# The last attention steps: who normalises the first feed-forward rows, and in what order TensorE takes the first gate

**Trace summary.** The page is one execution under the profiler, slowest core; times in us unless marked ns, Lnnn a source line. Parts: engine busy times, 40 slices in busy tenths (PEclk is TensorE's granted clock), DMA queues, the critical chain, the costliest instruction groups (busy, mean ns, idle before and its releaser), DMA issues.

```text
span 922.7 us, 20331 instructions
## 1 busy us (share of the span) xinstructions
PE 886.3 (96%) x6822; PEld 709.0 (77%) x6822; DVE 714.4 (77%) x1881; ACT 620.3 (67%) x1126; POOL 534.2 (58%) x501
## 2 busy tenths in 40 slices
PE   7889999999999999999999999999889999999997
PEld 6667777777777877778777767777568888888886
DVE  6877777667767767867776678999489999889984
ACT  3677777777777777777767777787755555555542
POOL 3987966876776786777769557875112222222222
PEclk9999999999999999999999999999999999999999
DMA  5676425243443433434244243600000000000000
GB/s 178 181 220 198 127 52 147 85 102 96 102 128 74 122 104 72 127 100 121 63 122 118 49 133 94 168 22 2 2 0 13 18 21 19 17 17 18 18 18 28
DMA packets 50412, 76.11 MB, mean 82 GB/s; under 512 B 5072, under 2 KB 21840, under 8 KB 50320
## 3 DMA queue, kind: packets, MB, share of 16 engines
q1 hardware_dynamic: 50192, 74.80, 29.8%
q10 hardware_dynamic: 128, 0.13, 0.1%
HBM read 45.16 MB, written 29.36 MB: 81 GB/s over the span
## 4 chain that ended last, share of the span: by engine, by line
PE 80%; issue 6%; ACT 6%; DVE 4%; POOL 2%; DMA 2%; SPq 1%; DVEq 0%; ACTq 0%
PE psum L1304 25%; PE psum L1451 12%; PE psum L1405 11%; PE psum L1689 9%; PE psum L1672 4%; PE psum L1674 4%; PE psum L1673 4%; PE psum L1326 3%; PE psum L1366 3%; ACT att L802 2%; DVE att L1163 2%; PE psum L1332 1%; PE psum L1343 1%; ACT att L809 1%; ACT att L753 1%
## 5 line engine op out<-in xcount | busy, mean ns | idle before, releaser
L1163 DVE CUSTOM_DVE_ANT_0 att<-psum,att 128x512 f32<-128x512 f32 x512 | 341.4, 686 | 142.6 <-PE psum L1405 140.8
L646 POOL TENSOR_TENSOR att<-att,neg_max 128x512 f32<-128x512 f32 x308 | 322.5, 1058 | 162.8 <-DVE neg_max L1163 160.5
L1304 PE MATMUL psum<-ident,att 128*128 128x128 f32 x2576 | 377.7, 274 | 19.8 <-ACT att L802 8.0
L802 ACT ACTIVATE att<-psum 128x512 f32<-128x512 f32 x512 | 297.9, 599 | 116.2 <-PE psum L1304 112.0
L1304 PEld LDWEIGHTS psum<-ident,att 128*128 128x128 f32 x2576 | 308.3, 140 | 87.3 <-ACT att L802 30.2
L1405 PE MATMUL psum<-stack 128*128 128x512 f32 x512 | 248.4, 486 | 3.4 <-DVE neg_max L1163 2.6
L727 POOL TENSOR_TENSOR att<-att 128x704 f32<-128x704 f32 x32 | 61.9, 1933 | 163.0 <-DVE att L1282 163.0
L809 ACT ACTIVATE att<-att,neg_max 128x512 f32<-128x512 f32 x204 | 147.2, 722 | 4.7 <-DVE neg_max L1163 4.7
L1405 PEld LDWEIGHTS psum<-stack 128*128 128x128 f32 x512 | 96.8, 189 | 36.6 <-issue 25.7
L1451 PE MATMUL psum<-att 128*32 128x256 f32 x2048 | 123.8, 382 | 0.0
L1689 PE MATMUL psum<-att 128*128 128x256 f32 x384 | 91.7, 380 | 2.7 <-ACT att L946 2.7
(11 more groups left out here) (123 smaller groups left out, 1103.4 us busy)
## 6 DMA issues: line engine op xcount, KB each, us to landing
stack<-qk_planes SPq DMA_DIRECT2D x124, 192.0 KB, 3.9
qk_planes<-q_hl SPq DMA_DIRECT2D x48, 256.0 KB
qk_planes<-k_hl SPq DMA_DIRECT2D x48, 256.0 KB
att<-in_fside_1xSxS_dram SPq DMA_DIRECT2D x32, 256.0 KB, 2.7
att<-in_ctx_dram SPq DMA_DIRECT2D x8, 512.0 KB, 7.5
out_dram<-att SPq DMA_DIRECT2D x32, 128.0 KB, 1.7
x<-in_x_dram SPq DMA_DIRECT2D x1, 2560.0 KB, 13.9
x<-in_x_dram SPq DMA_DIRECT2D x3, 512.0 KB, 6.2
```

The source lines that it names most:

```text
L646: pool.tensor_tensor(prob[:, slot, :], prob[:, slot, :], neg_max[:, slot:slot + 1].to_broadcast([P, S]), ALU.subtract).then_inc(less_pool, 1)
L802: act.activation(probT[:, u % 2, 2 * kk + r, :, (tt % 2) * P:(tt % 2 + 1) * P], src.rearrange("p (c t) -> p c t", c=SC), ACT.Exp, scale=1. ...
L1163: dve.tensor_tensor_reduce(out=prob[:, slot, :], in0=ps_score[:, SCORE_BANK[2 * S_ + r], :], in1=bias_m[:, tt, :], scale=-1.0, scalar=BIG, ...
L1304: return pe.transpose(out_, in_, ident[:, :])
```

**Timings so far.**

| what | value |
|---|---|
| time, median of 3 runs | 923.84 us (923.11 to 927.22) |
| the profiled execution | 924.68 us, its span 922.7 us |
| TensorE matmul busy | 886.3 us, 96% |
| VectorE busy | 714.4 us, 77% |
| ScalarE busy | 620.3 us, 67% |
| GpSimd busy | 534.2 us, 58% |
| TensorE busy from 655 to 660 us | 4.15 of 5 us |
| TensorE busy from 660 to 670 us | 6.92 of 10 us |
| TensorE busy from 670 to 690 us | 17.73 of 20 us |
| TensorE busy from 690 to 900 us | 208.58 of 210 us |

**Reference program.**

```python
def kernel_reference(x, ctx, ...):                    # x, ctx: (8, 512, 256)
    # attention: 16 heads of 16, 512 queries by 512 keys, with a bias and a key mask
    x = x + attention(layernorm(x), ctx, ctx, fside, mask, in_proj, out_proj)
    # feed-forward of width 704, every operand quantised in blocks of 16
    return x + ffn(layernorm(x), w_gate, w_up, w_down)

def fp4_quant_dequant(x):                             # along the last dim
    scale = max(|x| over the block of 16) / 6
    return nearest_of_grid(|x| / scale) * sign(x) * scale

def ffn(x):
    gate = q(x) @ q(w_gate).T
    y = q(x) @ q(w_up).T
    h = silu(gate) * y
    return q(h) @ q(w_down).T

def layernorm(x):
    return (x - mean(x)) / sqrt(var(x) + 1e-5)
```

**Patch.** On VectorE the first three feed-forward rows are normalised with one instruction each, ahead of or among its feed-forward steps; ScalarE no longer does these rows. ScalarE's order in the drain follows. VectorE takes its steps in another order around the last two normalisings of the attention output. On TensorE the first row's transposes stand ahead of the last values but one, the subtraction for its low part stands between the two groups of values, and the first gate stands ahead of the transposes of the last quad's output. The two pieces of TensorE's step become functions of their own (x_transposes, x_less_high) with the same content; that part of the diff is left out.

```diff
@@ -391,6 +391,9 @@
             for n in last:
                 step(n, n % 2)
 
+
+        EARLY = 3
+
         def live(m):
 
             return not isinstance(m, int) or 0 <= m < ROWS
@@ -905,7 +908,7 @@
 
                 if not live(m):
                     return
-                if isinstance(m, int) and m == 0:
+                if isinstance(m, int) and m == EARLY:
                     act.wait_ge(rstd2_ready, 2)
                     act.wait_ge(mv2_copied, 2)
 
@@ -916,7 +919,7 @@
                 wait(act, fxn_ready, m)
                 act.activation(f_xc, x1[:, one(m), :].rearrange("p o e -> p (o e)"), ACT.Identity,
                                bias=neg_mean2[:, one(m)]).then_inc(fxc_ready, 1)
-                act.wait_ge(fxc_ready, m + 1)
+                act.wait_ge(fxc_ready, m + 1 - EARLY)
                 wait(act, fxy_ready, m - 1)
                 act.activation(f_xn[:, par, :], f_xc, ACT.Copy, scale=rstd2[:, one(m)]).then_inc(fxn_ready, 1)
 
@@ -964,18 +967,13 @@
             batches(act, body)
 
             step(B, 0)
-            x_norm(0, 0)
-            step(B, 1)
             x_abs(0, 0)
-            step(B, 2)
-            x_norm(1, 1)
-            step(B, 3)
+            for S_ in range(1, T_LAG):
+                step(B, S_)
             x_high(0, 0)
+            x_abs(1, 1)
             x_low(0, 0)
-            x_abs(1, 1)
             take_O(N_OCT - 1, 1)
-            x_norm(2, 0)
-
             ffn_head(ffn_step, 0)
             take_oT(N_OCT - 1, 1, M0)
             ffn_loop(act, ffn_step, 1)
@@ -1285,13 +1283,28 @@
                     wait(dve, fha_ready, mh - 1)
                     dve.tensor_tensor(blocks(f_hy[:, 1 - par, :]), blocks(f_h), spread(f_r[:, 0:NHB], NHB), ALU.mult).then_inc(fhy_ready, 1)
 
+            def x_norm(m, par):
+
+                wait(dve, fxy_ready, m - 1)
+                dve.tensor_scalar(f_xn[:, par, :], x1[:, m, :], neg_mean2[:, m:m + 1], rstd2[:, m:m + 1],
+                                  ALU.add, ALU.mult).then_inc(fxn_ready, 1)
+
+
+            dve.wait_ge(biased, 2 * B * TILES)
+            dve.wait_ge(rstd2_ready, 1)
+            dve.wait_ge(mv2_copied, 1)
+            x_norm(0, 0)
+            x_norm(1, 1)
 
             dve.wait_ge(exp_ready, TILES * N_OCT - 2 * T_LAG)
+            ffn_head(step, -2)
+            x_norm(2, 0)
             weights_low(*WEIGHTS_AT[31])
-            ffn_head(step, -2, -1)
-            for h in range(2):
-                normalise(N_OCT - 1, 1, h, M1)
-            ffn_head(step, 0, 1)
+            ffn_head(step, -1)
+            normalise(N_OCT - 1, 1, 0, M1)
+            ffn_head(step, 0)
+            normalise(N_OCT - 1, 1, 1, M1)
+            ffn_head(step, 1)
             for i in range(2):
                 take_out(B - 1, i, (M0, M1)[i])
                 out_stats(B - 1, i)
...
@@ -1705,19 +1727,19 @@
             for S_ in range(T_LAG):
                 for r in range(2):
                     transpose_tile(B, S_, r)
-                if S_ == T_LAG - 1:
-                    for i in range(4):
-                        values(B, i)
                 if S_ == 2:
                     weights_free(7)
                     make_ot(4 * B - 2, M1)
-            ffn_head(ffn_step, -1)
+            x_transposes(0, 0)
+            for S_ in range(T_LAG):
+                values(B, S_)
+            x_less_high(0, 0)
             for S_ in range(T_LAG, V_LAG):
                 values(B, S_)
+            weights_free(PIECES - 1)
+            ffn_head(ffn_step, 0)
             pe.wait_ge(ot_taken, 4 * B - 1)
             make_ot(4 * B - 1, M1)
-            weights_free(PIECES - 1)
-            ffn_head(ffn_step, 0)
             make_oT(N_OCT - 1, 1, M0)
             pe.wait_ge(oT_taken, N_OCT)
             for i in range(2):
```

More of the change, by code:

```diff
@@ L1652, in body, with x_transposes, x_less_high @@
                             values(b, S_ - 3 + i)
+            def x_transposes(m, par):
+                if not live(m):
+                    return
+                pe.wait_ge(fxq_ready, m + 1)
+                wait(pe, fxlow_ready, m)
+                for c in range(EC):
+                    last = pe.matmul(ps_x[:, c * P:(c + 1) * P], f_xq[:, par, c * P:(c + 1) * P], ident[:, :],
+                                     start=c == 0, stop=False, is_transpose=True, skip_group_check=True)
+                last.then_inc(fxT_ready, 1)
+            def x_less_high(m, par):
+                if not live(m):
+                    return
+                pe.wait_ge(fxT_taken, m + 1)
+                pe.matmul(ps_x[:, 0:E], neg_ident[:, :], f_xqT_high[:, par, :, :], start=False, stop=True,
+                          skip_group_check=True).then_inc(fxlow_made, 1)
             def ffn_step(n, par):
@@ L1677, in ffn_step @@
                     last.then_inc(fgu_ready, 1)
[L1678 to L1685, removed]
+                x_transposes(n + 1, 1 - par)
                 def down(m, chunks):
@@ L1696, in ffn_step @@
                     down(n - 3, range(0, IC // 2))
[L1697 to L1700, removed]
+                x_less_high(n + 1, 1 - par)
                 if live(n - 3):
```

**Effect.** Run time stayed within half a per cent, down by 0.24%.

| | before | after |
|---|---|---|
| median of 20 runs | 924.56 us (922.48 to 927.22) | 921.85 us (919.87 to 925.23) |
| span of the profiled execution | 922.7 us | 919.8 us |

The medians differ by 2.7 us, 0.29%. The ratio of after to before is put at 0.9976, 95% interval 0.9966 to 0.9985, which is 2.2 us less (1.4 to 3.1).

What follows compares the result with a forecast made beforehand. TensorE's short waits between the last attention tiles and the steady feed-forward loop were taken to count, with hardly any after 691.8 us. 1.3 + 0.65 + 0.47 + 0.81 - 0.8 = 2.4 us saved: 921.4 us, between 919.8 and 923.0.

Steps and rivals of the forecast that it cites:

- ScalarE's exponentials come earlier, by 1.3 us: Drain's last transposed tiles: the last starts about 1.3 us earlier, from 1.03 us of normalising and half of 0.56 us idle.
- The new order of the first row's transposes and subtraction removes waits of 0.65 and 0.47 us: First feed-forward row on TensorE: transposes find input ready, values cover ScalarE's copy; waits of 0.65 and 0.47 us go.
- The gate in its new place trades 0.81 us for about 0.8 us: Last quad: first gate covers ScalarE's copy, saving 0.81 us; a new wait for VectorE's reciprocal and multiply costs about 0.8.
- Nothing later takes it back: After the second gate: TensorE's 1.01 us wait for GpSimd's first quantised row moves with that gate; no gain is lost.
- The way to the other side: Ahead of the output projection: subtraction, quad's normalising and copy queue on VectorE and ScalarE, about 3 us more, giving 924.5 us.

**Why the prediction was right in its size, and which steps were off.**

It said 921.4 us, from 919.8 to 923.0, and the median is 921.85 us. The difference was forecast as 2.4 us. It is 2.43 us in the part of the trace where the change acts, 2.7 us between the medians, and 2.2 us (1.4 to 3.1) by the ratio. That the time itself came within 0.5 us is in part luck: the forecast counted down from 923.84 us, the median of three runs, where twenty runs give 924.56, and in the other direction the medians differ by 0.3 us more than was forecast. The 2.43 us agree so closely because misses in the terms below cancel (0.2 us too little in one, 0.25 us too much in another).

**The main cause.** The first feed-forward rows are normalised on VectorE while that is idle, instead of on ScalarE in front of exponentials that TensorE waits for. Alone, with TensorE's order as before, this takes TensorE's time from the values matmuls ahead of the drain's last attention tiles to the output projection ("the stretch") from 21.83 to 19.85 us, and the kernel from 924.33 to 922.29 us. That is 1.98 of the 2.43 us that the whole change gains there; the rest is TensorE's new order, 0.6 us gained around the first row less 0.2 us lost around the gate.

- *ScalarE's exponentials come earlier, by 1.3 us.* TensorE is through the transposes of these tiles 1.36 us earlier in the kernel after and 1.27 us with the normalising alone: right. The sum was made on ScalarE, as 1.03 us of activations and half of an idle time of 0.56 us, and no row gave the half. On TensorE what went are waits of 0.77 and 0.42 us for exponentials.
- *The new order of the first row's transposes and subtraction removes waits of 0.65 and 0.47 us.* Both are gone, and this part of the stretch is 1.32 us shorter, 0.2 us more than the two waits. But the 0.65 us were put down to the order, and are the normalising's: with the normalising alone and the old order that wait is gone too and this part is 0.72 us shorter. The order adds 0.6 us to that (3.09 to 2.49 us). With the order alone, ScalarE normalising as before, the kernel is slower: TensorE waits 2.51 us for the row, and the time is 1.0028 (1.0017 to 1.0039) of the kernel before, medians 925.94 and 924.33 us.
- *The gate in its new place trades 0.81 us for about 0.8 us.* The new wait is 0.81 us, as counted. From the last values to the output projection TensorE still takes 0.25 us longer (9.63 instead of 9.38 us). That is the term which the sum had at nothing. The gate used to follow the quad's four transposes 0.38 us after their start (669.81 and 670.19 us); with a wait behind them the four take their whole 0.60 us, and the next four, after the wait, 0.66 us. With the gate put back and all else of the change kept, the stretch is 19.17 instead of 19.40 us, and the time 921.72 us, which can't be told from 921.85.
- *Nothing later takes it back.* From the output projection to the first hidden row's transposes it is 15.35 and 15.36 us, and from there to the end 230.9 us in both. VectorE's output adds do start earlier, at 676.72 instead of 678.98 us, but the second gate ends earlier still: VectorE's idle time ahead of that gate's row shrinks from 1.56 to 0.90 us. It is enough.
- *The way to the other side, 3 us through a queue on ScalarE and VectorE ahead of the output projection.* It did not come about in the kernel after, but a queue on ScalarE is real. With the gate alone moved ahead of the quad's transposes TensorE took 2.6 us longer and the median rose from 924.33 to 926.74 us: a wait of 1.15 us in place of 0.47 because ScalarE's table load and SiLU stood in front of its copy, about 0.25 us as above, and 1.69 us from a lower clock, on which the prediction had no term. In the kernel after, ScalarE has only one row to normalise ahead of the table load, which begins at 667.45 us; SiLU starts right behind it at 668.83 us, and the subtraction waits 0.47 us as before.

The Trainium skill, "ScalarE: Activation LUTs", section "What ACT_TABLE_LOAD costs", gives 1283 ns for the load and about 1380 ns for a drain with it. The load of 1.28 us agrees; of the drain these traces show nothing, as with the gate alone moved SiLU starts at 672.64 us, right at the end of the load that began at 671.35 us.

**What to carry to other kernels.**

A short operation on a serial engine is priced by what stands behind it in that engine's queue: activations of 0.5 us in front of exponentials cost TensorE 1.3 us and a further wait of 0.65 us, and both went when an engine with nothing to do took that work. Reorder the consumer only once the producer is early enough: each reordering on TensorE alone made this kernel slower by 0.3% (ratios 1.0028 and 1.0029), while in company with the earlier rows one gained 0.6 us in the trace and the other lost 0.2 us there, too little to be seen in the medians. When a gap is closed by moving work into it, look at what that work used to cover: here moving the first gate ahead of the last quad's transposes closed a wait of 0.81 us and opened another of 0.81 us.

**What the runs showed of the hardware.**

The clock that TensorE is granted fell to half, 1.2 instead of 2.4 GHz, in both kernels in which its waits in the drain grew. In the one with TensorE's order of the first row alone (finer stretches show a clock of 0.50 from 667 to 669.5 us) it followed a wait of 2.51 us, and 32 values matmuls took 3.18 us instead of 1.93. In the one with the gate alone moved (0.50 from 678 to 680.5 us) it followed waits of 1.15, 0.81 and 0.69 us with little work between them, and sixteen matmuls took 5.41 us instead of 3.72. The kernel after has waits of 0.47, 0.81 and 0.69 us in the same place and keeps a clock of 1.00 there. So the waits cost their own length and 1.25 and 1.69 us more in the work behind them. The Trainium skill, "TensorE: Matmul & The Clock Gate", section "HAM oscillation — how this bites in real kernels", describes such a fall for a loop whose waits for DMA let the clock fall again in every round; here the waits were for other engines, and the trace agrees that it falls and that the work behind the wait pays.

Such falls are the likely cause of most of the spread of one kernel's runs. By the span and the mean granted clock of each run, the kernel before has 14 runs at 1.000 (median 920.8 us) and 14 at 0.998 (median 922.5 us) of the 29 beside the experiments; the kernel after has 6 at 1.000 (918.3 us), 7 at 0.998 (919.8 us) and 7 at 0.996 (921.8 us). At equal clock the change is worth 2.5 and 2.7 us, though the runs of the two kernels were not made side by side; the kernel with the gate put back, which ran beside the kernel before, has 918.4 us at 1.000 and 919.9 us at 0.998, 2.4 and 2.6 us less. Two profiled executions show where such a fall can lie. TensorE's wait, and busy time and clock behind it, in the start of the kernel after, at 0.998:

```profile
13.67 2.90 PE L1624 MATMUL psum<-kv_hl,k_hl 128*128 128x512 f32 x6 [1.53 <-DVE k_hl L1126]
...
15.00:20.00 5.00, 5.00 (x20) 4.05 (x19) 3.26 (x4) 2.19 (x3) 0.18 (x1) 0.82 0.04 14
```

and of the kernel with the gate put back, at 1.000:

```profile
13.47 1.63 PE L1624 MATMUL psum<-kv_hl,k_hl 128*128 128x512 f32 x6 [1.53 <-DVE k_hl L1126]
...
10.00:20.00 10.00, 8.37 (x48) 7.04 (x47) 7.40 (x18) 5.78 (x13) 1.84 (x2) 1.00 0.51 177
```

The first values matmul of the two is at 49.26 and 47.62 us, with the same instructions ahead of it and the same wait of 1.53 us. All six profiled executions have this wait there; in five the clock fell at its end or within 2 us of it, in the sixth it didn't. So one and the same wait can be followed by a fall or not, and what decides it here stays open. The two kernels with one part of TensorE's order alone have no run at 1.000, 8 and 10 of them: their fall in the drain came in every run, if the mean clock is read so. Their profiled executions, both at 0.996, have two falls, one in the start and one in the drain. Set against the kernel before one fall apart (0.998 against 1.000, 0.996 against 0.998), the order of the first row alone costs 3.0 and 2.9 us and the gate alone 2.5 us, close to the 2.90 and 2.6 us of their traces.
